# Block 0 of a four-block convolution network moved from 32-row to 64-row TensorE tiles

## The diff under test

Each TensorE tile of block 0 has 64 rows, so two run side by side: images 0 and 1 take turns on the upper half, images 2 and 3 on the lower. A strip is stored with two image rows interleaved (pixel pairs), once for all column shifts, and stacked on 64 partitions in three ways: HL holds hi and lo, HH hi and hi of the next row, HC hi and hi of the next column. A product contracts both stacked parts at once: 9 of HL x WHI, 3 of HH x WLO, 1 of HC x WLO, 1 of HL x WLO, 14 in all. The lower half starts seven products ahead of the upper. ScalarE writes HL's hi, HH and HC, and moves the lo rows that GpSimd subtracts to their partitions; for the first strip VectorE and GpSimd do some of that. Weights' lo parts and the order of pixels in `para` and in the sums follow. The last group's addition is split in two pieces, not three.

```diff
-PLANE = (CR + 2) // 2 * W
-PROD_TAPS = 3 * TAPS
-SKEW = (0, 3, 10, 13)
+PAIRS = 6
+LOW_PAIRS = 4
+STEP = 2 * PW
+DONE_AT = (0, 2, 1, 3)
+BATCH_AT = (0, 2, 1, 3)
+FULL = TAPS + 5
+AHEAD = FULL // 2
+TILES = 2 * (NT - 1)
...
-        HI = sb("HI", [P, 2, 3, 2, PLANE], F32R)[0]
-        LO = sb("LO", [P, 2, 3, 2, PLANE], F32R)[0]
+        HL = sb("HL", [P, 2, 2, PAIRS * STEP], F32R)[0]
+        HH = sb("HH", [P, 2, 2, LOW_PAIRS * STEP], F32R)[0]
+        HC = sb("HC", [P, 2, 2, LOW_PAIRS * P], F32R)[0]
+        LS = sb("LS", [P, PAIRS * STEP], F32R)[0]
         WHI = sb("WHI", [P, TAPS, CH], F32R)[0]
-        WLO = sb("WLO", [P, TAPS, CH], F32R)[0]
+        WLO = sb("WLO", [P, 5, CH], F32R)[0]
...
+        def strip_source(p, n, s, shift, pairs, w=W):
+
+            at = UB[p:p + n, (s * CR + shift) * W:(s * CR + shift + 1) * W]
+            return bass.AP(tensor=at.tensor, offset=at.offset, ap=[at.ap[0], [4 * W, 2], [W, pairs], [1, w]])
+
+        def paired(ap):
+
+            return ap.rearrange("p (i c k) -> p k i c", c=PW, k=2)[:, :, :, 1:1 + W]
+
+        def column(p, n, s, b, dx):
+
+            to = HC[p:p + n, s % 2, b % 2, :].rearrange("p (i c k) -> p k i c", c=W, k=2)[:, :, :, 1 - dx:W]
+            return to, strip_source(p if n == P else 32 * b, n, s, 2, LOW_PAIRS, W - 1 + dx)
+
+        def first_lo(engine, b):
+
+            g = b ^ 1
+            return engine.tensor_tensor(paired(HL[32 * g:32 * g + 32, 0, b % 2, :]), strip_source(32 * b, C, 0, 0, PAIRS),
+                                        paired(HL[32 * b:32 * b + 32, 0, b % 2, :]).bitcast(F32), ALU.subtract)
+
+        def pair_pixels(m, p, g, b, row, dx):
+
+            a = (g % STRIP_T + row) * STEP + 2 * dx
+            return m[p:p + 2 * C, g // STRIP_T % 2, b % 2, a:a + P]
...
+            gp.wait_ge(hi_done, 2)
+            first_lo(gp, 3).then_inc(first_lo_by_pool, 1)
+            gp.wait_ge(first_lo_by_pool, 1)
+            gp.tensor_copy(*column(0, P, 0, 0, 0)).then_inc(first_shift_by_pool, 1)
+            gp.wait_ge(first_shift_by_pool, 1)
+            for i, (g, b, dx) in enumerate(((1, 0, 1), (3, 2, 1), (1, 1, 1), (3, 3, 1), (0, 1, 0), (2, 3, 0))):
+                gp.tensor_copy(*column(32 * g, C, 0, b, dx)).then_inc(first_shift_by_pool, 1)
+                gp.wait_ge(first_shift_by_pool, i + 2)
...
-                for dx in range(3):
-                    gp.wait_ge(hi_done, 3 * s + dx + 1)
-                    gp.tensor_tensor(strip_copy(LO, s, dx), strip_rows(s, dx), strip_copy(HI, s, dx).bitcast(F32), ALU.subtract).then_inc(lo_done, 1)
-
-            lo(0)
-            gp.wait_ge(w0_lo, 3)
-            lo(1)
+                gp.wait_ge(hi_done, 5 * s)
+                if s > 1:
+                    gp.wait_ge(lo_done, 4 * (s - 1))
+                gp.tensor_tensor(paired(LS[:, :]), strip_source(0, P, s, 0, PAIRS), paired(HL[:, s % 2, 1, :]).bitcast(F32), ALU.subtract).then_inc(low_rows, 1)
...
-                for dx in range(3):
-                    act.activation(strip_copy(HI, s, dx), strip_rows(s, dx), ACT.Copy).then_inc(hi_done, 1)
+                for st in (1, 0):
+                    act.activation(paired(HL[:, s % 2, st, :]), strip_source(0, P, s, 0, PAIRS), ACT.Copy).then_inc(hi_done, 1)
+
+            def hi_shifted(s):
+
+                for st in range(2):
+                    act.activation(paired(HH[:, s % 2, st, :]), strip_source(0, P, s, st, LOW_PAIRS), ACT.Copy).then_inc(hi_done, 1)
+                if s > 0:
+                    act.activation(*column(0, P, s, 0, 0), ACT.Copy).then_inc(hi_done, 1)
+                act.wait_ge(hi_done, 5 * s + 4)
+                for b in range(B):
+                    g = 32 * (b ^ 1)
+                    act.activation(paired(HH[g:g + 32, s % 2, b % 2, :]), strip_source(32 * b, C, s, 1 - b % 2, LOW_PAIRS), ACT.Copy).then_inc(shift_done, 1)
+                if s > 0:
+                    for g, b, dx in ((1, 0, 1), (3, 2, 1), (1, 1, 1), (3, 3, 1), (0, 1, 0), (2, 3, 0)):
+                        act.activation(*column(32 * g, C, s, b, dx), ACT.Copy).then_inc(shift_done, 1)
+
+            def lo_moved(s):
+
+                act.wait_ge(low_rows, s)
+                for b in range(B):
+                    g = 32 * (b ^ 1)
+                    act.activation(HL[g:g + 32, s % 2, b % 2, :], LS[32 * b:32 * b + 32, :].bitcast(F32), ACT.Copy).then_inc(lo_done, 1)
...
-            for s in range(2, NCH):
+            for s in range(1, NCH):
                 hi(s)
-                move_blocks(s - 2)
+                hi_shifted(s)
+                lo_moved(s)
+                if s >= 2:
+                    move_blocks(s - 2)
...
-            def product_tap(g, b, i):
-
-                n, tap = B * g + b, i % TAPS
-                first = g == 0 and i == 0
-                if first:
-                    pe.wait_ge(pq_by_vector, b + 1)
-                elif g == 1 and i == 0 and b % 2 == 0:
-                    pe.wait_ge(pt_by_vector, b // 2 + 1)
-                elif g == 1 and i == 0:
-                    pe.wait_ge(pt_by_scalar, b // 2 + 1)
-                elif i == 0:
+            def bank_free(n):
+
+                if n < B:
+                    pe.wait_ge(pq_by_vector, n + 1)
+                elif n < 2 * B and n % 2 == 0:
+                    pe.wait_ge(pt_by_vector, (n - B) // 2 + 1)
+                elif n < 2 * B:
+                    pe.wait_ge(pt_by_scalar, (n - B) // 2 + 1)
+                else:
                     pe.wait_ge(product_done, n - P_BANKS + 1 if n >= B + P_BANKS else n - 2 * B + 1)
-                if b == 0 and g % STRIP_T == 0:
-                    if i == 0:
-                        pe.wait_ge(hi_done, 3 * (g // STRIP_T + 1))
-                    elif i == TAPS:
-                        pe.wait_ge(lo_done, 3 * (g // STRIP_T + 1))
-                if n == 0 and tap % 3 == 0:
-                    if i < TAPS:
-                        pe.wait_ge(w0_hi, tap // 3 + 1)
-                    elif i >= 2 * TAPS:
-                        pe.wait_ge(w0_lo, tap // 3 + 1)
-                m, wt = ((HI, WHI), (LO, WHI), (HI, WLO))[i // TAPS]
-                ins = pe.matmul(product_bank(n), strip_pixels(m, b, g, tap), wt[32 * b:32 * b + 32, tap, :],
-                                start=(i == 0), stop=(i == PROD_TAPS - 1))
-                if i == PROD_TAPS - 1:
+
+            def product(g, b, pixels, weights, start, stop):
+
+                n = B * g + DONE_AT[b]
+                if start:
+                    bank_free(n)
+                ins = pe.matmul(product_bank(n), pixels, weights, start=start, stop=stop)
+                if stop:
                     ins.then_inc(tile_done, 1)
 
+            def pair(g, b, i):
+
+                p = 64 * (b // 2)
+                if i < TAPS:
+                    pixels, weights = pair_pixels(HL, p, g, b, i // 3, i % 3), WHI[p:p + 2 * C, i, :]
+                elif i < TAPS + 3:
+                    pixels, weights = pair_pixels(HH, p, g, b, 0, i - TAPS), WLO[p:p + 2 * C, i - TAPS, :]
+                elif i < TAPS + 4:
+                    a = g % STRIP_T * P
+                    pixels, weights = HC[p:p + 2 * C, g // STRIP_T % 2, b % 2, a:a + P], WLO[p:p + 2 * C, 3, :]
+                else:
+                    pixels, weights = pair_pixels(HL, p, g, b, 2, 2), WLO[p:p + 2 * C, 4, :]
+                product(g, b, pixels, weights, i == 0, i == FULL - 1)
+
+            def both(g, b, taps):
+
+                for i in taps:
+                    if g == 0 and i < TAPS and i % 3 == 0:
+                        pe.wait_ge(w0_hi, i // 3 + 1)
+                    pair(g, b, i)
+                    pair(g, b + 2, i)
+
+            def strip_in(g):
+
+                if g % STRIP_T == 0:
+                    s = g // STRIP_T
+                    pe.wait_ge(hi_done, 4 + 5 * s)
+                    pe.wait_ge(shift_done, 4 + 10 * s)
+                    pe.wait_ge(lo_done, 4 * s)
+
+            def upper(r):
+
+                x, i = divmod(r, FULL)
+                g, b = 1 + x // 2, x % 2
+                if b == 0 and i == 0:
+                    strip_in(g)
+                pair(g, b, i)
+
+            def lower(r):
+
+                j, i = divmod(r, AHEAD)
+                if j == 0:
+                    x, late = 0, 0
+                elif j >= 2 * TILES - 3:
+                    x, late = ((TILES - 2, 1), (TILES - 1, 0), (TILES - 1, 1))[j - 2 * TILES + 3]
+                elif j % 2 == 0:
+                    x, late = j // 2 - 1, 1
+                else:
+                    x, late = j // 2 + 1, 0
+                g, b = 1 + x // 2, 2 + x % 2
+                if b == 2 and late == 0 and i == 0:
+                    strip_in(g)
+                pair(g, b, AHEAD * late + i)
...
-            def block0(first, end):
-
-                for slot in range(first, end):
-                    for b in range(B):
-                        q = slot if slot < 2 * PROD_TAPS else max(slot - SKEW[b], 2 * PROD_TAPS)
```

(151 more changed lines are left out.)

22 lines of the change are left out of this document (1 added, 21 removed).

## The program it belongs to

```python
# x: (4, 32, 64, 64); four blocks, each x = x + conv_block(normalize(x)); block 0:
para = conv3x3(relu(conv1x1(u, pw) + pb), cw) + cb           # (B, 16, pixels)
xu = conv_general_dilated_patches(u, (3, 3), padding=1)       # (B, 32 * 9, pixels)
t = einsum('goje,bgjp->bgoep', W, xu)                         # 32 outputs x 16 bases
out = einsum('bgoep,bep->bgop', t, para)
```

## Where the time went without the edit

| what | value |
|---|---|
| time, median of 3 runs | 367.36 us (367.27 to 369.94) |
| span of the profiled execution | 365.7 us |
| TensorE busy | 347.1 us (95%) |
| TensorE weight loads busy | 283.0 us (77%) |
| VectorE / GpSimd / ScalarE busy | 244.3 / 134.3 / 97.3 us |
| share of block 0's matmul line (L878) in the chain that ended last | 54% |

### One profiled run, no edit

The page is one execution under the profiler, slowest core; times in us unless marked ns, Lnnn a source line. Parts: engine busy times, 40 slices in busy tenths (PEclk is TensorE's granted clock), DMA queues, the critical chain, the costliest instruction groups (busy, mean ns, idle before and its releaser), DMA issues.

```text
span 365.7 us, 13097 instructions
## 1 busy us (share of the span) xinstructions
PE 347.1 (95%) x5860; PEld 283.0 (77%) x5860; DVE 244.3 (67%) x376; ACT 97.3 (27%) x225; POOL 134.3 (37%) x276
## 2 busy tenths in 40 slices
PE   4999999999999999999999999799999899899994
PEld 3568899999999999999999999333486622567572
DVE  4675878888879788888797889443431557902262
ACT  1552003424125025131250050100051259432200
POOL 3537767849888060050430010426020066400001
PEclk9999999999999999999999999999999989899998
DMA  7913000001102103012024804340000000032023
GB/s 238 236 25 98 3 3 2 4 2 43 47 4 53 38 8 83 2 39 53 3 66 99 186 9 102 79 127 3 0 2 4 1 2 0 0 72 56 4 88 147
DMA packets 11689, 18.55 MB, mean 51 GB/s; under 512 B 3761, under 2 KB 4273, under 8 KB 11505
## 3 DMA queue, kind: packets, MB, share of 16 engines
q1 hardware_dynamic: 11056, 16.66, 18.0%
q10 hardware_dynamic: 576, 1.05, 0.8%
HBM read 6.13 MB, written 2.10 MB: 23 GB/s over the span
## 4 chain that ended last, share of the span: by engine, by line
PE 87%; DVE 7%; DMA 2%; issue 1%; ACT 1%; POOL 1%; POOLq 0%; SPq 0%; DVEq 0%; ACTq 0%
PE ps L878 54%; PE ps L985 8%; PE ps L1082 5%; PE ps L1107 5%; PE ps L950 3%; PE ps L1026 3%; PE ps L1050 3%; DMA X<-in_x 2%; PE ps L932 2%; PE ps L1066 2%; PE ps L1016 1%; DVE UB L1136 1%; DVE S L1324 1%; DVE PROD L1170 1%; PE ps L944 1%
## 5 line engine op out<-in xcount | busy, mean ns | idle before, releaser
L878 PE MATMUL ps<-WHI,HI 32*128 32x512 f32 x1152 | 147.5, 385 | 0.5 <-DVE PQ L1140 0.5
L878 PE MATMUL ps<-WHI,LO 32*128 32x512 f32 x1152 | 147.5, 385 | 0.0
L878 PE MATMUL ps<-WLO,HI 32*128 32x512 f32 x1152 | 146.8, 384 | 0.0
L878 PEld LDWEIGHTS ps<-WHI,HI 32*128 32x128 f32 x1152 | 131.3, 183 | 1.2 <-DVE PQ L1140 0.6
L878 PEld LDWEIGHTS ps<-WHI,LO 32*128 32x128 f32 x1152 | 130.9, 183 | 1.4 <-issue 1.0
L878 PEld LDWEIGHTS ps<-WLO,HI 32*128 32x128 f32 x1152 | 131.2, 183 | 0.6
L1170 DVE TENSOR_TENSOR PROD<-ps,PT 128x512 f32<-128x512 f32 x128 | 85.2, 683 | 28.2 <-PE ps L878 28.2
L1178 DVE TENSOR_REDUCE RED<-PROD 128x64 f32<-128x1024 f32 x64 | 78.1, 1220 | 2.2
L529 POOL TENSOR_TENSOR LO<-UB,HI 128x630 fp32r<-128x630 f32 (+1 forms) x24 | 34.8, 1481 | 63.3 <-ACT HI L733 55.2
L769 ACT ACTIVATE SUMS<-TURN 32x128 f32<-32x128 f32 x112 | 34.5, 308 | 53.0 <-DVE TURN L1186 51.7
L733 ACT ACTIVATE HI<-UB 128x630 fp32r<-128x630 f32 (+1 forms) x24 | 15.8, 723 | 92.5 <-PE ps L878 83.9
(11 more groups left out here) (239 smaller groups left out, 318.7 us busy)
## 6 DMA issues: line engine op xcount, KB each, us to landing
SK<-X SPq DMA_DIRECT2D x104, 64.0 KB, 2.0
RA<-in_w SPq DMA_DIRECT2D x12, 192.0 KB, 5.2
out_x<-OT SPq DMA_DIRECT2D x8, 256.0 KB, 2.1
SK<-X SPq DMA_DIRECT2D x4, 384.0 KB, 6.0
YQ<-IMG SPq DMA_DIRECT2D x16, 66.0 KB, 2.5
X<-in_x ACTq DMA_DIRECT2D x4, 256.0 KB, 5.9
X<-in_x SPq DMA_DIRECT2D x4, 256.0 KB, 5.6
W2A<-in_w2a SPq DMA_DIRECT2D x4, 144.0 KB, 2.3
```

Of the source, the lines that this page charges most:

```text
L878: ins = pe.matmul(product_bank(n), strip_pixels(m, b, g, tap), wt[32 * b:32 * b + 32, tap, :], start=(i == 0), stop=(i == PROD_TAPS - 1))
```

## A guess before measuring

The prediction took block 0 as bound by TensorE at 0.227 us a product: +4.1 us for 18 more products, +0.2 for the first group's extra one, about -0.7 at the end, giving 371.0 us, range 361.5 to 374.

## On the chip

Run time went up by 3.7%.

The changed kernel takes 382.48 us (median of 4, 377.93 to 383.65) against 367.31 us before (366.38 to 369.94): a ratio of 1.0366, 95% interval 1.0298 to 1.0434. Ratios and their intervals are of fast runs alone, and one of these four (383.65) is a slow one, so the ratio is nearer to 1 than that of the two medians. The changed kernel is slower by 15 us, outside the predicted range of 361.5 to 374.

A forecast was written before the change was run, and what follows sets the result against it.

The forecast's parts named there:

- TensorE sets the pace: Block 0: ScalarE waits for TensorE before every strip; strips begin 24.48 us apart, 0.227 us for each product.
- a tile's product has a price of its own: Block 0: 0.227 us is the price of one tile's product, not of four tiles sharing a load path.
- The other side of the forecast: Block 0: four-way row tiling costs; at 0.217 to 0.219 us a product, about 363 us; faster by over 1% had 0.33.
- the price was taken over unchanged: Block 0 after the first group: 868 products instead of 850, 18 more at 0.227 us, +4.1 us.
- VectorE and GpSimd prepare the first strip while they wait: Start of block 0: first strip prepared in waiting time; only the first group's extra product was counted, +0.2 us.
- The end of block 0: End of block 0: images 0 and 2 finish 14 products early and one statistics piece goes, about -0.7 us.
- ScalarE's strip work: Block 0: grows from 1.98 us to an estimated 12 us, beside 5.11 us of moves, within 24.48 us.

## Review

### Why the change made the kernel slower, and why the prediction missed by 11.5 us

**The main cause.** Block 0 is bound by TensorE, and what a tile of TensorE pays is the product, not the matmul instruction. The change halved the instructions but gave each tile 28 products of 512 columns for a group of 128 pixels where it had 27, and each product became longer. From the second group to the end of block 0 TensorE needs 868 products in 201.92 us (0.2326 us each) instead of 850 in 192.40 us (0.2264). That is +9.5 of the +15.0 us between the profiled executions. 18 more products at the old price are 4.1 us of it; 868 x 0.0062 us, the higher price, are the other 5.4.

**Right: TensorE sets the pace, and a tile's product has a price of its own.** The prediction read from the last 15 products of the kernel before, 0.231 us apart by its sum with two tiles and then one at work, that the price does not fall with fewer tiles or fewer loads. (The sum counts from the first start of the other image; the nine products of image 3 themselves begin 0.2267 us apart.) With half the columns in every product the distance fell to 0.118 us with loads of 0.186 us still in front of every matmul, so loads do not set it. The other side of the forecast, that row tiling on four tiles is what costs and that two tiles would come to 0.217 to 0.219 us a product and about 363 us, did not come. It was taken from full-array matmuls; these begin 0.216 us apart once their first, longer distance is left out (18 from 270.88 to 274.76 us in the kernel before), and the 512-column products on row tiles came no lower than 0.224 us in either kernel from 60 to 220 us.

**Wrong: the price was taken over unchanged.** The prediction put 0.227 us, the price of the 32-row products, on the new 64-row ones; they take 0.2323 us by the 26.02 us between strips. This term was mis-sized: +4.1 us were forecast for the stretch, +9.5 came. What makes a product 5.6 ns longer stays open. With 32 rows of each tile left in the sums strips stayed 26.0 to 26.1 us apart, so it isn't the 64 rows; with pixels and weights both read at multiples of 128 bytes they stayed 26.0 us apart, so it isn't alignment to 128 bytes; moving only the weights and what lies behind them by 64 bytes left 26.04 us. Two 32-row tiles in the old storage ran at 0.2267 us in the one group that was at full clock, and two tiles in strict alternation at 0.2267 us in the last products of the kernel before, so it isn't the number of tiles by itself, and hardly their taking turns. And with 256 columns the changed kernel comes to 0.118 us and the one before to 0.119. ScalarE's doubled work isn't in it: in the changed kernel seven products take 1.63 us while ScalarE works (42 to 49 us) and while it stands still (50 to 55 us). Nor is it the order in which one half runs seven products ahead: in the first group both halves run the same product side by side, and from 31.86 to 33.26 us their starts are 0.2325 us apart as well. What is left is which operands the two tiles read at the same time: the changed kernel's distances vary from 0.224 to 0.240 us and, with pixels and weights aligned, are longest at the same places of the order again and again, while those of the kernel before are all 0.226 or 0.227 us. No run separates that from the new storage of the pixels.

**Wrong: "VectorE and GpSimd prepare the first strip while they wait".** VectorE had 2.76 us to wait before; its three new subtractions take 4.79 us. The first, which began ahead of GpSimd's, takes 0.96 us; three at that price would have ended near 18.4 us, almost in time for the 18.20 us at which VectorE began before with PQ, the step that TensorE's first products wait for. But GpSimd runs its own subtraction and its copies of the same strip beside them, and the second and third of VectorE's end 0.8 us after the GpSimd operation that was running ends, which reads as a wait for it. The Trainium skill states such a lock on its page "SBUF — State Buffer", section "SBUF: two separate sides": a VectorE operation with two SBUF inputs and a GpSimd operation that reads SBUF exclude each other for the whole instruction. The trace agrees with that: 2.50 us where 0.96 are needed, and GpSimd's copy beside the third took 1.26 us, against 0.66 us in the run without VectorE's second and third subtraction. No run took GpSimd's work away instead. TensorE stood still for 2.64 us, its granted clock was at 0.50 (1.2 GHz) from 22 to 23 us, soon after it had begun again at 20.82, and 20 products took 4.24 us; with two of the three subtractions left out the pause was 0.55 us, the clock stayed at 1.00, the 20 products took 2.71 us and the second group began 3.07 us earlier. So +3.6 us came where +0.2 had been forecast, and 3.1 of it is the late VectorE.

**Right: the end of block 0, and ScalarE.** Images 0 and 2 finish 14 products early and the statistics have a piece less; from the end of block 0's products to block 1's first matmul 0.5 us are saved, 0.7 had been forecast. All of it is the earlier finish: the step with one piece less, from the last sum's start to the finished statistics' last operation, takes 2.73 us (241.27 to 244.00) where it took 2.76 (228.61 to 231.37). ScalarE's strip work takes 13.9 us, not the estimated 12, and fits.

**Not foreseen: 2.4 us behind the change.** Blocks 2 and 3 run the same code, 12.6 us later, until a stretch with many short waits, in which the granted clock is at 0.50 for parts of the time in either kernel, and for longer in this run of the changed one. From block 1's first matmul to block 3's that is 6.8 us of the trace before and 10.2 us of the one after, and over eight traces the length of this part goes with that time. With its weights moved, the kernel before had 3.4 us at 0.50 and took 85.0 us for this part, where it took 85.9; the changed kernel and variants of its block 0 took 83.6 us with none, 85.2 with 3.4, 86.7 with 6.8 and 88.3 with 10.2 or more. With as much time at 0.50 the two kernels differ by less than 1 us here. How much of the time is at 0.50 varies from run to run: the changed kernel's times spread from 377.93 to 383.65 us, those of the kernel before from 364.65 to 370.46 over all its runs. No run here shows that the change causes it.

The sum, by the traces: 3.6 + 4.1 + 5.4 - 0.5 + 2.4 = 15.0 us. Of the 11.5 us between forecast and result, 5.4 are the longer product, 3.4 the start, 2.4 the clock behind block 0 and 0.2 the end of block 0; 0.1 is the difference between traces and medians.

### What to carry to other kernels

Where TensorE's row tiles are each streaming without a break, count products of a tile, not instructions: halving the matmuls and the loads gave nothing back here, and 28 products instead of 27 at an unchanged price are already 1/27 more of the stretch. Price a new tile shape by its own measured distance between starts and not by that of the old one, since 5.6 ns on 868 products were more than the extra products themselves. Work that is moved into an idle stretch of VectorE has to be priced beside what GpSimd does in the same stretch: the same subtraction took 0.96 us ahead of GpSimd's and 2.50 us behind it. And a pause of TensorE can cost twice, here 2.64 us as the pause and 1.5 us as the lower clock behind it (20 products in 4.24 us instead of 2.71).

### What the runs showed of the hardware that was not expected

- VectorE's 32x768 subtraction from SBUF took 0.96 us when it began before GpSimd's, and 2.50 us when GpSimd's was already running.
- At a granted clock of 0.50 products with a new weight load each began 0.427 us apart on both tile shapes, which is 512 columns at 1.2 GHz and nothing over.
- A product with a new weight load each, on row tiles, cost at a clock of 1.00 0.2267 us (32 rows, four tiles, or two, or one) or 0.2323 us (64 rows, or 32 of them, on two tiles in the changed kernel) for 512 columns, 13 and 19 ns over the 213.3 ns of 512 columns at 2.4 GHz, which is half of the 0.427 us. The Trainium skill, page "TensorE: Matmul & The Clock Gate", section "Wait — 56ns, not 53.3ns?", gives about 2.5 ns over for back-to-back matmuls. The full-array matmuls of the kernel before agree with it (0.216 us each from 270.88 to 274.76 us, with 256 columns that take as long as 512 steps); on row tiles the measurement differs, and it decides.
- Moving the weights and the buffers behind them by 64 bytes raised the distance between strips of the kernel before from 24.48 to 24.72 us and changed nothing in the changed kernel.
- With two 32-row tiles in the kernel before, the granted clock fell to 0.50 at 54 us, 2 us after one tile had begun to work alone, and did not come back while the two tiles were at work (92.16 us for 216 products, 0.4267 us each, strip after strip). It came back at 753.8 us, behind block 0, when full-array matmuls had run since 749.9. In the changed kernel with 32-row products, on two tiles throughout, it was at 0.50 from 22 to 28 us and at 1.00 from 30 to 311 us.
